# The tail of a one-layer vision tower with eight experts: ScalarE's order, its root table, and who issues the output stores

## The chip, the cores and the metric

The kernel runs on one core of one Trainium2 chip. The metric is device time in microseconds (us) of one launch, as the median of the runs of a kernel. Names of engines are those of the profile: PE (TensorE; PEld its weight load), DVE (VectorE), ACT (ScalarE), POOL (GpSimd), SP (SyncE, which only issues DMAs here). A name with a q, such as ACTq or SPq, is that engine's sequencer, which takes instructions in program order, waits for semaphores, issues DMAs, and hands work to the engine.

## The reference

Sixteen images of 3 x 96 x 96 are cut into 36 patches each; a class token goes in front, so that there are 16 x 37 = 592 tokens of width 256. What follows is, per token:

```python
h = tokens @ W.T + b + pos_embedding                  # class token in front
h = layernorm(h + causal_attention_with_rope(h))      # one head, width 256
logits = h @ gate                                     # 8 experts
weights, selected = top_k(logits, 2); weights = softmax(weights)
eo[e] = (silu(h @ w1[e]) * (h @ w3[e])) @ w2[e]       # inner width 1024
h = layernorm(h + sum over the two selected experts of weight * eo[e])
```

Everything is float32. Each token uses two of the eight experts.

## The kernel before

The tokens are kept in NG = 6 groups, five of 111 tokens (three images) and one of 37. Groups are rows of tiles: `mix[:, g, :]` is group g with a token on each partition and 256 columns.

The work runs in stages: patch embedding, attention, the first layernorm (into `h1`), routing, and then eight expert passes in the order of the experts' load, each over the tokens that chose it (208 at first, 128 in the last pass). A pass gathers its tokens, multiplies (L773 and L872 in the profile), and scatters its results to DRAM rows, one row for each token's first and one for its second choice. PE is the busiest engine through all of this.

The tail is what the change touches. Three sources have to meet for each group:

- The passes 0 to 5: their rows are read back (L459) into `y_tok`, and DVE sums them with `h1` while the last pass runs (L1352 and L1359), into `mix`.
- Pass 6 (called LATE): its rows are scattered to `late_rows` in DRAM, and SP reads them back into `late_tok`, one DMA for each group (L466). ACT multiplies them by the token's weight (L1051), and POOL adds them to `mix` (L554) and so makes `mix3`, which occupies the tile that the profile calls `resid`.
- Pass 7 (the last): PE multiplies (L887) into one PSUM bank, ACT copies the result out to `y_last` (L1045), and PE brings its rows back to the groups with a selection matrix, two matmuls for each group (L924).

Then for each group DVE adds the matmul's result, weighted, to `mix3` (L1438, called the sum below; its tile appears as `v_sb`), takes statistics (L1166 and L1171), ACT takes the root of the variance (L957), DVE inverts it (L1176), POOL computes the shift (L516), and ACT normalises groups 0 to 3 (L963) while DVE normalises groups 4 and 5 (L1203). Each engine's order is written out by hand: DVE runs sum(g), aggregate(g-1), inverse(g-2), statistics(g) and so on, and ACT runs root(0), root(1), normalise(0), root(2), normalise(1), ..., root(5). The result of a group goes out in two stores, because `parts(g)` splits it into the largest multiple of 16 rows and the rest: 96 and 15 rows for groups 0 to 4, 32 and 5 rows for group 5. SP issues all twelve, group by group (L490). Its last waits are for all stores to land.

Two things in ACT's program matter. Its order ahead of the normalisation is: copy of the selection matrix (L1040), wait for PE's last product, `y_last` copy, wait for the weights, six scalings of late rows, each with a wait for its group's read. Then comes a branch (`further_passes`), which each engine takes only if an expert had more tokens than its pass holds; its body uses the Silu function. The value for the branch is read by L360. Behind the branch come the roots:

```python
for g in range(NG + 1):
    if g < NG:
        root(g, s_mv2, s_std2)
    if g >= 1 and g - 1 not in BY_VECTOR:
        normalise(g - 1, mix2, out_sb, s_shift2, s_out)
```

Functions such as Silu and Sqrt need a table in ACT; a helper, `load_table(func, use)` (L931), runs the function on one element so that its table is loaded early. The loads themselves (ACT_TABLE_LOAD) are placed at compile time, ahead of an activation that needs them, and have its line. `finished(engine, g, ...)` makes an engine wait until group g is normalised.

Of the kernel before, what the change touches and what calls it, by code (L numbers as in the profile page):

```python
# [8 lines left out]
ACT = mybir.ActivationFunctionType  # L9
# [12 lines left out]
D = 256  # L22
# [5 lines left out]
GT = GB * T  # L28
NG = -(-B // GB)
GROUP = [min(GT, TOK - g * GT) for g in range(NG)]  # L30
E, INNER = 8, 1024
# [5 lines left out]
WIDTH = (SLOTS, SLOTS, 176, 168, 160, 156, 144, 128)  # L37
HALF_W = tuple(w // ST for w in WIDTH)
LAST = E - 1
# [13 lines left out]
REST = NG + 1 - BATCHES[1][0]  # L53
NEG = -1e30
BY_VECTOR = (NG - 2, NG - 1)
WARM = 9
GROUP_WARM, ROUTE_WARM, SELECT_WARM = 1, 4, 3

# [46 lines left out]
def vit_layer(nc, patches, tok_w, vecs, attn_w, bf, gate, w1, w3, w2, consts, out):  # L105
# [5 lines left out]
    out_rows = out.rearrange("b j d -> (b j) d")  # L111

    with ExitStack() as ctx:
        def sb(name, shape, dt=F32):
            return ctx.enter_context(nc.sbuf_tensor(name, shape, dt))

        def sem(name):
            return ctx.enter_context(nc.semaphore(name))


        bank = ctx.enter_context(nc.psum_tensor("bank", [128, 8, 512], F32))
# [91 lines left out]
        y_last = sb("y_last", [WIDTH[LAST], D])  # L213
# [18 lines left out]
        out_sb = pre  # L232
# [69 lines left out]
        s_y_mm = sem("s_y_mm")  # L302
        s_y = sem("s_y")
        s_yT_mm = sem("s_yT_mm")
        s_yr = sem("s_yr")
# [16 lines left out]
        s_out = sem("s_out")  # L322
        s_out_late = sem("s_out_late")
        s_out_dram = sem("s_out_dram")
# [33 lines left out]
        def further_passes(eng):  # L358

            return eng.If(eng.value_load(most[0:1, 0:1], min_val=0, max_val=TOK) > 0)  # L360
# [18 lines left out]
        def parts(g):  # L379

            whole = GROUP[g] // 16 * 16
            return (0, whole), (whole, GROUP[g])

        def finished(eng, g, by_scalar, by_vector):

            if g in BY_VECTOR:
                eng.wait_ge(by_vector, BY_VECTOR.index(g) + 1)
            else:
                eng.wait_ge(by_scalar, g + 1)
# [10 lines left out]
        LAST_Y_BANK = 4  # L400
# [5 lines left out]
        def _(sp):  # L406
# [79 lines left out]

            for g in range(NG):
                finished(sp, g, s_out, s_out_late)
                for p0, p1 in parts(g):
                    sp.dma_start(out_rows[g * GT + p0:g * GT + p1, :], out_sb[p0:p1, g, :]).then_inc(s_out_dram, 16)  # L490
            sp.wait_ge(s_out_dram, 16 * 2 * NG)
            sp.wait_ge(s_h1_dram, 16 * 2 * NG)
# [4 lines left out]
        def _(pool):  # L497
# [13 lines left out]
            def shifts(groups, std_inverted, done):  # L511

                for g in groups:
                    n = GROUP[g]
                    pool.wait_ge(std_inverted, g + 1)
                    pool.tensor_scalar(shift[0:n, g:g + 1], mv[0:n, g, 0:1], rstd[0:n, g:g + 1], -1.0,  # L516
                                       ALU.mult, ALU.mult).then_inc(done, 1)

            shifts(range(BY_VECTOR[0]), s_rstd, s_shift)

# [53 lines left out]

            shifts(range(BY_VECTOR[0]), s_rstd2, s_shift2)


        @block.tensor
        def _(pe):
            def keep_warm(n, banks):  # L580

                for k in range(n):
                    pe.matmul(bank[:, banks[k % len(banks)], :], warm_b[:, 0:128], warm_b[:], start=True, stop=True)  # L583

            pe.wait_ge(s_warm, 1)
            keep_warm(WARM, (7,))

# [340 lines left out]
        def _(act):  # L928
# [4 lines left out]
            def values_in(j):  # L933
                act.wait_ge(s_v_mm, j + 1)
                for g in (2 * j, 2 * j + 1):
                    n = GROUP[g]
                    last = act.activation(v_sb[0:n, g, :], bank[0:n, VALUE_BANK[j], (g % 2) * D:(g % 2 + 1) * D], ACT.Copy)
                last.then_inc(s_v, 1)
# [15 lines left out]
            def root(g, mv_ready, done):  # L954
                n = GROUP[g]
                act.wait_ge(mv_ready, g + 1)
                act.activation(std[0:n, g:g + 1], mv[0:n, g, 1:2], ACT.Sqrt, bias=eps_col[0:n, :]).then_inc(done, 1)  # L957

            def normalise(g, source, target, ready, done):

                n = GROUP[g]
                act.wait_ge(ready, g + 1)
                act.activation(target[0:n, g, :], source[0:n, g, :], ACT.Identity, scale=rstd[0:n, g:g + 1],  # L963
                               bias=shift[0:n, g:g + 1]).then_inc(done, 1)
# [22 lines left out]
            for g in range(NG + 3):  # L987
# [5 lines left out]
                if g == 2:  # L993
                    values_in(2)
                if 2 <= g < NG + 2 and g - 2 not in BY_VECTOR:
                    normalise(g - 2, pre, h1, s_shift, s_h1)
# [44 lines left out]
                                      bank[0:WIDTH[LAST], 7, :].bitcast(BF16)[:, g0 * 128:g1 * 128].rearrange("p (g c) -> p g c", c=128)[:, :, 0:n],  # L1041
                                      ACT.Copy)
            last.then_inc(s_selT, 1)
            act.wait_ge(s_y_mm, E)
            act.activation(y_last[:], bank[0:WIDTH[LAST], LAST_Y_BANK, 0:D], ACT.Copy).then_inc(s_yr, 1)  # L1045

            act.wait_ge(s_last_w, 1)
            for g in range(NG):
                n = GROUP[g]
                act.wait_ge(s_late_tok[g], 16)  # L1050
                act.activation(late_tok[0:n, g, :], late_tok[0:n, g, :], ACT.Copy, scale=last_w[0:n, 0, g:g + 1]).then_inc(s_late, 1)  # L1051

            with further_passes(act):
                all_stored(act)
# [12 lines left out]
            for g in range(NG + 1):  # L1067
                if g < NG:
                    root(g, s_mv2, s_std2)
                if g >= 1 and g - 1 not in BY_VECTOR:  # L1070
                    normalise(g - 1, mix2, out_sb, s_shift2, s_out)


        @block.vector
# [419 lines left out]
```

## Time and profile before

| | us |
|---|---|
| median of 3 runs | 193.62 (193.26 to 194.51) |
| the profiled execution, its own time | 193.47 |
| its span, first to last instruction | 191.5 |
| mean granted TensorE clock in the span, of full speed | 0.983 |

Times in the rows are from the start of the span. The profiled execution's own time is 1.97 us longer than its span; the difference lies around the span and is taken as fixed.

### The profile page before, as it was taken

What the parts mean: (1) busy time and instruction counts of PE and PEld (TensorE: products, weight loads), DVE (VectorE), ACT (ScalarE), POOL (GpSimd) and SP (SyncE); (2) the same over time, 40 slices, a digit from 0 to 9 for tenths busy, and PEclk for the clock granted to TensorE, in tenths of its full rate; (3) what the DMA queues carried; (4) which work ended last, traced back from release to release, by engine and by line L of the source; (5) the groups of instructions that cost most, each with busy time, mean ns of one, the idle gap of its engine ahead of it and who ended that gap; (6) DMA issues with size and microseconds to landing.
All of it is one profiled execution on the core that took longest, in us unless ns stands there. A gap on an engine that the chain in (4) does not pass through costs nothing.

```text
span 191.5 us, 3259 instructions
## 1 busy us (share of the span) xinstructions
PE 179.3 (94%) x1192; PEld 161.4 (84%) x1192; DVE 81.0 (42%) x321; ACT 51.3 (27%) x147; POOL 41.4 (22%) x57
## 2 busy tenths in 40 slices
PE   7989999999999999999999999999999999999810
PEld 3657788757779999999999999999999999999600
DVE  0031785587787430244035315215314213138582
ACT  3000014877011211321132042033032033043581
POOL 2000381020002212122231303403303304030460
PEclk9999999999999999999999999999999999999985
DMA  5999622223029539614951991693595594824103
GB/s 188 356 394 372 268 105 105 103 97 104 0 70 428 209 87 382 227 48 130 368 204 39 340 352 41 240 372 115 195 328 203 202 360 159 227 55 121 30 25 104
DMA packets 10921, 37.13 MB, mean 194 GB/s; under 512 B 2028, under 2 KB 5211, under 8 KB 7703
## 3 DMA queue, kind: packets, MB, share of 16 engines
q1 hardware_dynamic: 9591, 34.48, 50.0%
q0 software_dynamic: 1312, 2.42, 4.2%
q8 instruction: 10, 0.16, 0.4%
q14 instruction: 8, 0.07, 0.1%
HBM read 32.35 MB, written 4.54 MB: 193 GB/s over the span
## 4 chain that ended last, share of the span: by engine, by line
PE 85%; DMA 3%; DVE 3%; SPq 2%; ACT 2%; issue 1%; ACTq 0%; POOLq 0%; POOL 0%; DVEq 0%
PE bank L773 37%; PE bank L872 18%; PE bank L606 4%; DMA patch_sb<-patches 3%; PE bank L595 3%; PE bank L748 3%; PE bank L626 3%; PE bank L739 2%; PE bank L583 2%; PE bank L887 2%; PE bank L684 2%; PE bank L764 2%; PE bank L636 1%; PE bank L756 1%; PE bank L705 1%
## 5 line engine op out<-in xcount | busy, mean ns | idle before, releaser
L773 PE MATMUL bank<-xT,w_sb 128*128 128x208 f32 (+6 forms) x512 | 76.4, 307 | 0.2 <-DVE xT L1341 0.2
L773 PEld LDWEIGHTS bank<-xT,w_sb 128*128 128x128 f32 x512 | 73.8, 190 | 0.5 <-DVE xT L1341 0.5
L1367 DVE TENSOR_TENSOR hid<-gated,bank 128x208 f32<-128x208 f32 (+6 forms) x64 | 21.0, 329 | 76.7 <-ACT gated L1028 76.7
L872 PE MATMUL bank<-hid,w_sb 128*128 128x208 f32 (+5 forms) x224 | 35.0, 314 | 0.0
L1028 ACT ACTIVATE gated<-bank 128x208 f32<-128x208 f32 (+6 forms) x64 | 19.9, 311 | 53.3 <-PE bank L773 53.3
L872 PEld LDWEIGHTS bank<-hid,w_sb 128*128 128x128 f32 x224 | 33.1, 190 | 0.2
L527 POOL DMA_INDIRECT xg<-h_rows,tok_idx x14 | 13.8, 987 | 54.6 <-DVE tok_idx L1255 34.9
L539 POOL DMA_INDIRECT home_rows<-y_sb,home_idx x12 | 11.8, 980 | 37.5 <-issue 30.4
L1009 ACT ACTIVATE yT<-bank 128x416 f32<-128x416 f32 (+5 forms) x7 | 3.2, 462 | 38.6 <-PE bank L872 38.6
L595 PE MATMUL bank<-patch_sb,tok_w_sb 128*128 128x288 f32 x48 | 12.3, 410 | 0.9 <-DMA patch_sb<-patches 0.9
L595 PEld LDWEIGHTS bank<-patch_sb,tok_w_sb 128*128 128x128 f32 x48 | 9.0, 190 | 4.2 <-DMA patch_sb<-patches 1.9
L1249 DVE TENSOR_SCALAR sel<-cst,place_at 111x208 bf16<-111x208 f32 (+6 forms) x48 | 11.2, 304 | 0.0
L583 PE MATMUL bank<-warm_b 128*128 128x512 bf16 x26 | 8.9, 450 | 1.2 <-DVE warm_b L1084 1.2
L606 PE MATMUL bank<-hT,attn_w_sb 128*128 128x296 f32 x32 | 8.1, 412 | 0.0
L1114 DVE SCALAR_TENSOR_TENSOR rope_t<-bank,vec,cst 128x296 f32<-128x296 f32 x16 | 7.3, 520 | 1.7 <-PE bank L606 1.7
L507 POOL TENSOR_TENSOR qk<-rope_t 128x296 f32<-128x296 f32 x4 | 3.2, 812 | 21.2 <-DVE rope_t L1114 21.2
L606 PEld LDWEIGHTS bank<-hT,attn_w_sb 128*128 128x128 f32 x32 | 6.1, 190 | 1.9
L975 ACT ACTIVATE vf_w<-bank 128x512 f32<-128x512 f32 x1 | 0.6, 597 | 25.4 <-PE bank L618 25.4
L748 PEld LDWEIGHTS bank<-tid_b,sel 111*104 111x104 bf16 (+6 forms) x96 | 6.5, 119 | 0.9 <-DVE sel L1249 0.4
L748 PE MATMUL bank<-tid_b,sel 111*104 111x3 bf16 (+6 forms) x96 | 7.1, 184 | 0.1
L583 PEld LDWEIGHTS bank<-warm_b 128*128 128x128 bf16 x26 | 2.8, 121 | 3.9 <-issue 2.2
L626 PE MATMUL bank<-vf_w,hT 128*111 128x256 f32 (+1 forms) x24 | 5.9, 380 | 0.0
(137 smaller groups left out, 167.8 us busy)
## 6 DMA issues: line engine op xcount, KB each, us to landing
w_sb<-w SPq DMA_DIRECT2D x24, 1024.0 KB, 6.7
patch_sb<-patches SPq DMA_DIRECT2D x6, 288.0 KB, 5.2
home_rows<-y_sb SPq DMA_DIRECT2D x4, 304.0 KB
patch_sb<-home_rows SPq DMA_DIRECT2D x5, 224.0 KB, 4.5
attn_w_sb<-attn_w SPq DMA_DIRECT2D x1, 1024.0 KB, 8.8
tok_w_sb<-tok_w SPq DMA_DIRECT2D x3, 256.0 KB, 3.8
late_rows<-y_sb SPq DMA_DIRECT2D x2, 304.0 KB
late_tok<-late_rows SPq DMA_DIRECT2D x5, 112.0 KB, 2.2
```

What stands on the lines that cost most here:

```text
L527: pool.indirect_dma_start(xg[0:h, par, t, :], None, h1_dram[:, :], bass.IndirectOffsetOnAxis(tok_idx[0:h, par, t, :], 0)).then_inc(s_xg[pa ...
L539: pool.indirect_dma_start(rows[:, :], bass.IndirectOffsetOnAxis(home_idx[0:h, p, t, :], 0), y_sb[0:h, par, t, :], None).then_inc(s_y_dram[ ...
L583: pe.matmul(bank[:, banks[k % len(banks)], :], warm_b[:, 0:128], warm_b[:], start=True, stop=True)
L595: last = pe.matmul(bank[:, 2 * half + m, 0:HALF_P], tok_w_sb[:, k, m * 128:(m + 1) * 128], patch_sb[:, half, k, :], start=(k == 0), stop=( ...
L606: last = pe.matmul(bank[:, 4 * (1 - half) + 2 * w + eo, 0:HALF_T], attn_w_sb[:, w, k, eo * 128:(eo + 1) * 128], hT[:, k, half * HALF_T:(ha ...
L626: last = pe.matmul(bank[0:n, VALUE_BANK[g // 2], (g % 2) * D:(g % 2 + 1) * D], hT[:, k, cols(g)], vf_w[:, k, :], start=(k == 0), stop=(k = ...
L748: last = pe.matmul(bank[0:h, 7, 3 * t:3 * t + 3], sel[0:n, buf, g, t * h:(t + 1) * h], tid[0:n, g, :], start=(g == 0), stop=(g == NG - 1))
L773: last = pe.matmul(bank[:, m % 4, which * SLOTS:which * SLOTS + width], w13_sb[:, par, which, c0:c0 + 128], x[:, k, 0:width], start=(k == ...
L872: last = pe.matmul(bank[:, 4, m * w:(m + 1) * w], w2_sb[:, par, t, m * 128:(m + 1) * 128], hid[:, t, 0:w], start=(t == 0), stop=(t == MT - 1))
L1028: act.activation(gated[:, m % 2, 0:w], bank[:, m % 4, 0:w], ACT.Silu).then_inc(s_silu, 1)
L1249: last = dve.tensor_scalar(sel[:, p % 3, g, 0:w], iota[:, 0:w], place_at[:, g, p:p + 1], None, ALU.is_equal)
L1367: dve.tensor_tensor(hid[:, m, 0:w], gated[:, m % 2, 0:w], bank[:, m % 4, SLOTS:SLOTS + w], ALU.mult).then_inc(s_hid, 1)
```

## The change

ACT's six scalings of late rows, with their waits, go ahead of the wait for PE's last product and of the `y_last` copy. A call that loads the Sqrt table stands right behind that copy, ahead of the branch. The second store of each of the groups 2 to 5 (15, 15, 15 and 5 rows) is taken out of SP's list and issued by ACT at the end of its program.

```diff
+BY_SYNC = 2
...
             for g in range(NG):
                 finished(sp, g, s_out, s_out_late)
-                for p0, p1 in parts(g):
+                for p0, p1 in parts(g)[0:2 if g < BY_SYNC else 1]:
                     sp.dma_start(out_rows[g * GT + p0:g * GT + p1, :], out_sb[p0:p1, g, :]).then_inc(s_out_dram, 16)
...
             last.then_inc(s_selT, 1)
+            act.wait_ge(s_last_w, 1)
+            for g in range(NG):
+                n = GROUP[g]
+                act.wait_ge(s_late_tok[g], 16)
+                act.activation(late_tok[0:n, g, :], late_tok[0:n, g, :], ACT.Copy, scale=last_w[0:n, 0, g:g + 1]).then_inc(s_late, 1)
             act.wait_ge(s_y_mm, E)
             act.activation(y_last[:], bank[0:WIDTH[LAST], LAST_Y_BANK, 0:D], ACT.Copy).then_inc(s_yr, 1)
-
-            act.wait_ge(s_last_w, 1)
-            for g in range(NG):
-                n = GROUP[g]
-                act.wait_ge(s_late_tok[g], 16)
-                act.activation(late_tok[0:n, g, :], late_tok[0:n, g, :], ACT.Copy, scale=last_w[0:n, 0, g:g + 1]).then_inc(s_late, 1)
+            load_table(ACT.Sqrt, 2)
...
                 if g >= 1 and g - 1 not in BY_VECTOR:
                     normalise(g - 1, mix2, out_sb, s_shift2, s_out)
+            for g in range(BY_SYNC, NG):
+                finished(act, g, s_out, s_out_late)
+                p0, p1 = parts(g)[1]
+                act.dma_start(out_rows[g * GT + p0:g * GT + p1, :], out_sb[p0:p1, g, :]).then_inc(s_out_dram, 16)
```

## Rows read from the trace of the kernel before

**Rows 1.** The page, busy time of each engine over the span.

```profile
PE 179.3 (94%) x1192; PEld 161.4 (84%) x1192; DVE 81.0 (42%) x321; ACT 51.3 (27%) x147; POOL 41.4 (22%) x57
```

**Rows 2.** Chain that ended last, in order of time: start us, us, what.

```profile
175.41 3.67 PE bank L887 x16
...
179.10 0.02 ACT y_last L1045
...
180.18 1.69 ACT late_tok L1051 x4
...
181.89 1.28 ACT L957
...
183.18 0.30 ACT std L957
```

**Rows 3.** Timeline of SP, whole tail: start us, us, queue, line, DMA, count.

```profile
173.95 2.67 SPq L466 DMA_DIRECT2D late_tok<-late_rows  x6
185.00 5.17 SPq L490 DMA_DIRECT2D out<-pre  x12
```

**Rows 4.** Timeline of SP, 190 us to the end: the last store's issue.

```profile
189.85 0.32 SPq L490 DMA_DIRECT2D out<-pre  x1
```

**Rows 5.** Stretches of the tail, busy by engine, PE clock, DMA share, GB/s.

```profile
core 0: us, PE busy (x) PEld busy (x) DVE busy (x) ACT busy (x) POOL busy (x), PEclk, DMA share, GB/s
...
178.00:178.25 0.25, 0.25 (x2) 0.20 (x2) 0.25 (x1) 0.00 (x0) 0.00 (x0) 1.00 0.00 0
...
186.00:187.00 1.00, 0.00 (x0) 0.00 (x0) 0.95 (x7) 0.95 (x3) 0.26 (x1) 0.50 0.51 146
...
189.00:190.00 1.00, 0.00 (x0) 0.00 (x0) 0.00 (x0) 0.00 (x0) 0.00 (x0) 0.50 0.44 122
```

**Rows 6.** Timeline of ACT: start us, us, line, op, out<-in, count [idle before <-releaser].

```profile
175.45 0.72 ACT L1040 ACTIVATE selT<-bank 128x555 f32<-128x555 bf16 x2
179.10 0.38 ACT L1045 ACTIVATE y_last<-bank 128x256 f32<-128x256 f32 x1 [2.93 <-PE bank L887]
179.38 2.49 ACT L1051 ACTIVATE late_tok<-late_tok,last_w 111x256 f32<-111x256 f32 x6
...
184.37 0.60 ACT L963 ACTIVATE pre<-v_sb,shift,rstd 111x256 f32<-111x256 f32 x1 [0.71 <-POOL shift L516]
```

**Rows 7.** The reads of L466: time from issue to landing.

```profile
DMA to landing us min/median/max: 1.9/2.1/2.2
```

**Rows 8.** Timeline of POOL: additions of late rows, first shift.

```profile
179.96 4.13 POOL L554 TENSOR_TENSOR resid<-late_tok,mix 111x256 f32<-111x256 f32 x6 [7.54 <-ACT late_tok L1051]
184.08 0.26 POOL L516 TENSOR_SCALAR shift<-mv,rstd 111x1 f32<-111x1 f32 x1
```

**Rows 9.** Timeline of PE, 179.9 to 180.15 us: the selection's second matmul onward.

```profile
179.91 0.81 PE L924 MATMUL bank<-y_last,selT 128*111 128x256 f32 x3
```

**Rows 10.** Timeline of DVE, sums 0 and 3 to 5, inverse 0, last normalisation.

```profile
180.79 0.48 DVE L1438 SCALAR_TENSOR_TENSOR v_sb<-bank,last_w,resid 111x256 f32<-111x256 f32 x1 [1.99 <-PE bank L924]
...
183.51 0.16 DVE L1176 RECIPROCAL rstd<-std 111x1 f32<-111x1 f32 x1 [0.45 <-ACT std L957]
...
183.91 0.47 DVE L1438 SCALAR_TENSOR_TENSOR v_sb<-bank,last_w,resid 111x256 f32<-111x256 f32 x1
...
184.76 0.47 DVE L1438 SCALAR_TENSOR_TENSOR v_sb<-bank,last_w,resid 111x256 f32<-111x256 f32 x1
...
187.60 0.40 DVE L1203 TENSOR_SCALAR pre<-v_sb,mv,rstd 37x256 f32<-37x256 f32 x1
```

**Rows 11.** Groups of ACT by form: table loads and their one-element calls ahead.

```profile
L931 ACT ACT_TABLE_LOAD x3 | 3.8, 1283 | 0.8 <-PEq L1488 0.7
...
L931 ACT ACTIVATE unread<-eps_col 1x1 f32<-1x1 f32 x3 | 0.6, 202 | 0.0
```

**Rows 12.** The kernel's closing line, L113: when ACT's sequencer reached it.

```profile
L113 ACTq DRAIN x1: 567/567/567, 186.8 to 186.8; - x1
```

**Rows 13.** DMA issues of three lines: shortest, median, longest ns, first and last start.

```profile
L490 SPq DMA_DIRECT2D out<-pre x12: 322/376/466, 185.0 to 189.8; - x12
L466 SPq DMA_DIRECT2D late_tok<-late_rows x6: 314/428/433, 173.9 to 176.2; - x6
L428 SPq DMA_DIRECT2D h_rows<-y_sb x1: 1582/1582/1582, 9.6 to 9.6; - x1
```

**Rows 14.** The page, POOL's scatters: mean ns of one is the second number.

```profile
L539 POOL DMA_INDIRECT home_rows<-y_sb,home_idx x12 | 11.8, 980 | 37.5 <-issue 30.4
```

**Rows 15.** The reads of L459, beside heavier traffic: time from issue to landing.

```profile
DMA to landing us min/median/max: 2.7/4.5/4.9
```

More of the change, by code:

```diff
@@ L1043, in _ @@
             last.then_inc(s_selT, 1)
-            act.wait_ge(s_y_mm, E)
-            act.activation(y_last[:], bank[0:WIDTH[LAST], LAST_Y_BANK, 0:D], ACT.Copy).then_inc(s_yr, 1)
             act.wait_ge(s_last_w, 1)
@@ L1051, in _ @@
                 act.activation(late_tok[0:n, g, :], late_tok[0:n, g, :], ACT.Copy, scale=last_w[0:n, 0, g:g + 1]).then_inc(s_late, 1)
+            act.wait_ge(s_y_mm, E)
+            act.activation(y_last[:], bank[0:WIDTH[LAST], LAST_Y_BANK, 0:D], ACT.Copy).then_inc(s_yr, 1)
+            load_table(ACT.Sqrt, 2)
             with further_passes(act):
```

## The prediction

> **What bounds the kernel now.** I read the page's busy times first: PE is busy 94% of the span [rows 1], and nothing in the change touches the stretch where that is so. So I went to the chain of waits and followed its last 16 us [rows 2]. PE's last product ends at 179.08 (175.41 + 3.67), ACT copies it at 179.10, then the chain stays on ACT: the scalings of late rows until 181.87, a table load of 1.28 us from 181.89, the first root at 183.18. So for 4 us behind PE's end ACT sets the pace. SP's timeline comes next: the twelve stores are issued without a break from 185.00 for 5.17 us [rows 3], the last from 189.85 on [rows 4], while DVE normalises its last group at 187.60 to 188.00 [rows 10]. In that stretch the DMA engines are busy only 0.44 to 0.51 of the time [rows 5]. So the end is set by two things in a row: ACT's order until about 184, then SP's issuing. From the start of the last issue to the end of the span is 191.5 - 189.85 = 1.65 us, which I keep; the execution is 1.97 us longer than its span.
>
> **Step 1, the late rows earlier.** ACT is free from 176.17 (175.45 + 0.72) and idle for 2.93 us before the `y_last` copy [rows 6]. The reads are issued from 173.95, the last at 176.2 [rows 3, 13], and land 1.9 to 2.2 us later [rows 7]: group 0 at about 176.05, group 5 at 178.1 (no DMA is busy in 178.00 to 178.25 [rows 5]). The six scalings take 2.49 us in a row [rows 6], a pitch of 0.40 and 0.50 for the last. In their new place they follow the landings: the first from 176.2, the last from about 178.3 to 178.8. PE ends at 179.08, so the copy still starts at 179.10 and the move costs nothing, with 0.28 us of cover. If the cover goes, each us of later landing is a us on the copy.
>
> POOL's additions started at 179.96, behind the first scaled group, at 0.69 us each (4.13 for six), and kept POOL until 184.09 [rows 8]. They now run from about 176.8 to 180.9 and nobody waits for them. What is late next is PE: the first sum on DVE started at 180.79 [rows 10], because the first addition ended then. PE's second matmul for group 0 starts at 179.91 [rows 9]; with a single one's 0.38 us it ends at 180.29, so the sum can start at 180.33. That is 0.46 us.
>
> **Step 2, the table.** Before, the load waited for the scalings, root 0 ended at 183.48, inverse 0 came at 183.51 and sum 3 only at 183.91 [rows 2, 10]. Undisturbed, DVE needs 0.85 us for each group (sums 3 and 4 start at 183.91 and 184.76 [rows 10]); with sum 0 at 180.33, sum 3 could start at 182.90.
>
> Now the copy ends at 179.48; a load of 1.28 and a one-element call of 0.20 [rows 11] keep ACT until 181.0. I expect a second load. The branch's body uses Silu, so code behind it can't rely on the root table whichever way it was reached, and the load of before has the root's own line. That load takes ACT to 182.29. Root 0, wanted at 181.80, then runs from 182.30 to 182.58; inverse 0 follows at 182.63 instead of 182.52, and sum 3 starts at 183.03. Without a second load it is 182.90. DVE is thus ahead by 183.91 - 183.03 = 0.88 us (1.01 without); of this 0.42 is the stall at the inverse. The call for the table therefore brings nothing of its own: with the reordering alone a load behind the branch would have been done in time.
>
> The Trainium skill, page "ScalarE activation tables: per-element evaluation and per-set limits", section "Table sets in the compiler and the runtime", says that table loads are placed per block. The load under the root's line agrees; by the rule there are two loads now, and read the other way the sum would be 0.13 us smaller.
>
> Behind sum 3 everything keeps its distances. Shift 0 waited for POOL until 184.08 [rows 8]; it now follows its inverse at 182.85, so normalisation 0 starts at 183.14 instead of 184.37 [rows 6]. From group 1 on ACT, POOL and DVE follow DVE's 0.85 us. DVE's end moves from 188.00 to 187.12, group 0 is ready at 183.74, group 3 at 186.31, group 4 at 186.30.
>
> **Step 3, the stores.** SP's issues are 0.44 us apart ((189.85 - 185.00) / 11 [rows 3, 4]). From 183.77 on SP now issues eight. It issues as groups get ready and has its last at 187.15, right behind group 5. ACT's four come when its sequencer has handed out root 5. In the trace of before that sequencer reached the closing line at 186.8 [rows 12]; 0.88 earlier is 185.92. Groups 2 and 3 are ready at 185.47 and 186.31, so ACT issues at 185.95, 186.39, 186.83 and 187.27, if an issue costs ACT what it costs SP. The last issue moves from 189.85 to 187.27: **2.58 us less**, of which 0.88 is DVE's earlier end and 1.70 the queue's shorter lag behind it (1.85 before, 0.15 now). Behind the stores nothing is late next but their landing, whose 1.35 us until SP goes on stays inside the 1.65.
>
> ACT issued no DMA before, so its cost is bounded by the nearest rows: 0.31 us, the shortest issue of SP, and 1.58 us, the longest of three lines [rows 13]; POOL's scatters lie between with 0.98 [rows 14]. At 0.31 the last issue is the one at 187.15, 2.70 less. At 0.98 ACT's fourth starts at 185.95 + 3 x 0.98 = 188.89, 0.96 less. At 1.58 it starts at 190.69, 0.84 more. I take 0.44: the same kind of instruction with the same sizes, and SP's twelve all lie between 0.32 and 0.47 [rows 13].
>
> The Trainium skill, page "DMA: Bandwidth & Descriptors", section "Issuing engines are not separate DMA queues", says that issuing from several engines only saves the sequencer's time, usually small beside the DMA. Here that time is all there is: issues fill 5.17 us while the DMA engines are half idle; by the rule's "usually" step 3 would bring little, by the rows 1.70.
>
> **The sum.** 193.47 - 0.88 - 1.70 = 190.89 us, from the profiled execution; the median, 193.62, lies 0.15 above it, so 190.9 is 1.4% under the median. A measurement of this kernel can tell about 1%, or 1.94 us, from no change: the border is at 191.68.
>
> **Rivals.** *Issues of SP and ACT share something and come one at a time.* From 185.95 seven are left (four small ones, and the large ones of groups 3, 4 and 5): the last starts at 185.95 + 6 x 0.44 = 188.59, 1.26 less, 192.2 us. For it: nothing in the trace shows two sequencers issuing at once. Against it: SP's issues take 0.32 to 0.47 whatever their size, which looks like a sequencer's own work. The same page of the Trainium skill, section "Queues, rings and completion order", says that SP and ACT have a ring each but no descriptor generator of their own; no row of this trace shows that either way.
>
> *An issue costs ACT as much as POOL's scatters*, 0.98 us: 192.5 us. For it: nothing but the row's nearness; against it: those are another kind of transfer.
>
> *ACT's issues take the place of SP's as the bound, and dearly* (the slower side): place, ACT's queue behind root 5; price, 1.58 us each, as SP's issue of L428; it decides from 1.30 us an issue on, where 185.95 + 3 x 1.30 reaches 189.85. At 1.58 the time is 194.3 us. For it: that row exists. Against it: it is one of the three lines' nineteen issues.
>
> *The late rows land late, and the copy with them.* The reads of L459, in heavier traffic, took 4.5 us [rows 15]; at that, group 5 lands at 180.7, the copy starts at 181.2 and sum 0 at 182.45. DVE ends at 189.1 (6.66 behind sum 0, without the stall), the last store is issued at 189.25: 192.9 us. Against it: pass 6's reads run alone and agree within 0.3 us.
>
> *The change doesn't spare a table load's place* is in the forecast already; if one load suffices it is 190.8 us.
>
> **How the numbers follow.** Forecast, with or without the second load: 0.60 (own range 190.4 to 191.6). Shared issuing: 0.17. An issue of about 1 us: 0.10. Late landing: 0.06. Dear issues: 0.05. The rest, 0.02, are gains beyond the forecast. Range 190.4 to 192.6: it takes in the forecast, the shared case and the 0.98 case, and leaves out the late landing, the dear issues, and what lies half a us below the forecast. Faster by over 1% (under 191.68): the forecast, the rest, and a small part of shared issuing, 0.63. Within 1%: most of the shared and 0.98 cases and the late landing, 0.32. Slower by over 1%: dear issues, 0.05.
>
> **What would show each step.** Step 1 is right if ACT's scalings end before 179.1, the copy still starts there, and DVE's first sum starts near 180.3; wrong if the copy waits for a read. Step 2: two loads between 179.5 and 182.3, and sum 3 near 183.0; one load would put it at 182.9. Step 3: DVE's end near 187.1, SP's last issue right behind it, four issues of ACT from about 185.95, 0.44 apart, overlapping SP's; if issues on SP grow longer while ACT issues, or never overlap, the shared rival holds. The forecast is wrong if the last issue starts after 188.1, where the gain falls below 1% of the median.

## The result

The changed kernel takes 192.12 us (median of 22 runs, 191.44 to 194.77) against 193.63 us before, measured beside it in 22 runs. The ratio is 0.9931, 95% interval 0.9905 to 0.9956: about 1.3 us faster. The forecast was 190.9 us, 2.6 us faster than the profiled execution of before. The direction holds, the gain is half of what was forecast.

Executions differ by some us in what lies ahead of the tail, so tail times are told from the start of the `y_last` copy, called C. It stands at 179.10 in the profile of before, at 178.75 in that of after, and between 178.48 and 182.73 in those of the experiments. All lines of kernel.py behind the first hunk are numbered higher in the changed kernel. The ends of the spans are read to 0.01 us from the stretches shown further down, 191.54 before and 189.87 after; the forecast's end is that of before less its 2.58 us.

| from C, us | before | forecast | after |
|---|---|---|---|
| sum 0 starts | 1.69 | 1.23 | 2.09 |
| sum 3 starts | 4.81 | 3.93 | 4.65 |
| DVE's last normalisation ends | 8.90 | 8.02 | 8.74 |
| last store's issue starts | 10.75 | 8.17 | 9.16 |
| span ends | 12.44 | 9.86 | 11.12 |

The tail is 1.32 us shorter, which is the measured gain within its interval. What differs ahead of C, 0.35 us in these two executions, is not the change's: DVE's last-pass sums, the first of which starts 7.97 us ahead of C in both, already come 0.35 us earlier.

**Where the time stands now.** First ACT in the changed kernel, in order of time; the columns are those of [rows 6].

```profile
175.71 2.82 ACT L1049 ACTIVATE late_tok<-late_tok,last_w 111x256 f32<-111x256 f32 x6
178.75 0.38 ACT L1051 ACTIVATE y_last<-bank 128x256 f32<-128x256 f32 x1 [0.22 <-PE bank L888]
179.16 1.28 ACT L932 ACT_TABLE_LOAD   x1
180.45 0.20 ACT L932 ACTIVATE unread<-eps_col 1x1 f32<-1x1 f32 x1
180.66 1.28 ACT L958 ACT_TABLE_LOAD   x1
182.30 0.29 ACT L958 ACTIVATE std<-mv,eps_col 111x1 f32<-111x1 f32 x1 [0.36 <-DVE mv L1176]
```

The scalings are done when PE ends: ACT is idle for 0.22 us ahead of the copy, where it was idle for 2.93 [rows 6], and the copy is not delayed. Two loads of the same table stand behind it, with the one-element call between them. The root then waits 0.36 us for DVE's statistics: the tables are not late, DVE is.

DVE's last four last-pass sums in the kernel before:

```profile
176.91 0.48 DVE L1352 SCALAR_TENSOR_TENSOR v_sb<-patch_sb,choice_w,h 111x256 f32<-111x256 f32 x1
177.42 0.48 DVE L1359 SCALAR_TENSOR_TENSOR mix<-patch_sb,choice_w,v_sb 111x256 f32<-111x256 f32 x1
177.82 0.47 DVE L1352 SCALAR_TENSOR_TENSOR v_sb<-patch_sb,choice_w,h 37x256 f32<-37x256 f32 x1
178.33 0.48 DVE L1359 SCALAR_TENSOR_TENSOR mix<-patch_sb,choice_w,v_sb 37x256 f32<-37x256 f32 x1
```

And DVE in the changed kernel: its last-pass sums, then sum 0, sum 3 and the last normalisation.

```profile
176.16 0.48 DVE L1364 SCALAR_TENSOR_TENSOR mix<-patch_sb,choice_w,v_sb 111x256 f32<-111x256 f32 x1
176.56 0.95 DVE L1357 SCALAR_TENSOR_TENSOR v_sb<-patch_sb,choice_w,h 111x256 f32<-111x256 f32 x1
177.55 0.83 DVE L1364 SCALAR_TENSOR_TENSOR mix<-patch_sb,choice_w,v_sb 111x256 f32<-111x256 f32 x1
178.30 0.94 DVE L1357 SCALAR_TENSOR_TENSOR v_sb<-patch_sb,choice_w,h 37x256 f32<-37x256 f32 x1
...
179.28 0.83 DVE L1364 SCALAR_TENSOR_TENSOR mix<-patch_sb,choice_w,v_sb 37x256 f32<-37x256 f32 x1
180.84 0.48 DVE L1443 SCALAR_TENSOR_TENSOR v_sb<-bank,last_w,resid 111x256 f32<-111x256 f32 x1 [0.74 <-PE bank L925]
...
183.40 0.47 DVE L1443 SCALAR_TENSOR_TENSOR v_sb<-bank,last_w,resid 111x256 f32<-111x256 f32 x1
...
187.09 0.40 DVE L1208 TENSOR_SCALAR pre<-v_sb,mv,rstd 37x256 f32<-37x256 f32 x1
```

And POOL's additions in the changed kernel, which answer to [rows 8].

```profile
176.31 5.06 POOL L555 TENSOR_TENSOR resid<-late_tok,mix 111x256 f32<-111x256 f32 x6 [4.23 <-ACT late_tok L1049]
```

POOL's first addition starts inside the first sum shown, which still takes 0.48 us, as all did before. The four sums that start beside an addition, from 176.56 on, take 0.83 to 0.95 each, and the six additions take 5.06 us in place of 4.13. Sum 0 starts at 180.84, although its addition is long done and PE's second matmul for it ended near 179.94. The row puts the wait down to PE; what came between is in the rows of the line that reads the branch's value, on DVE's sequencer (start to the nearest 0.1 us). The first row is of the kernel before, the others of the changed one.

```profile
L360 DVEq TENSOR_LOAD <-most x1: 545/545/545, 178.3 to 178.3; - x1
...
L361 DVEq TENSOR_LOAD <-most x1: 543/543/543, 179.3 to 179.3; - x1
...
L361 DVEq COMPARE_BRANCH  x1: 72/72/72, 180.2 to 180.2; - x1
```

DVE's sequencer comes to the branch only when it has handed out its last sum, at 179.28 (178.33 in the kernel before, 1.30 us earlier counted from C), and sum 0 follows 1.56 us after that one's start: about 1.0 for the value and the branch, and 0.57 that no row names.

The stores in the changed kernel: SP's eight, SP's last, ACT's first and last.

```profile
184.18 3.80 SPq L491 DMA_DIRECT2D out<-pre  x8
...
187.53 0.45 SPq L491 DMA_DIRECT2D out<-pre  x1
...
186.33 0.64 ACTq L1076 DMA_DIRECT2D out<-pre  x1
...
187.91 0.31 ACTq L1076 DMA_DIRECT2D out<-pre  x1
```

SP now issues as groups come ready, and the last issue follows DVE's end by 0.42 us instead of 1.85. From the last issue to the end of the span, before and after (columns as in [rows 5]):

```profile
189.85:191.54 1.69, 0.00 (x0) 0.00 (x0) 0.00 (x0) 0.00 (x0) 0.00 (x0) 0.50 0.13 33
...
187.91:189.87 1.96, 0.00 (x0) 0.00 (x0) 0.00 (x0) 0.00 (x0) 0.00 (x0) 0.50 0.32 90
```

The prediction's 1.65 was taken from a span that is printed to 0.1 us; it is 1.69, and 1.96 now.

### The profile page after: what moved, and what is told of

Same layout as the page of the kernel before. It is cut to its first block, busy times and chain, and to the rows that moved or that the text cites. A ratio compares the mean times of both kernels' runs of the same rounds, so it can differ in the third digit from the quotient of the medians.

```text
span 189.9 us, 3261 instructions
## 1 busy us (share of the span) xinstructions
PE 180.2 (95%) x1192; PEld 162.3 (85%) x1192; DVE 82.7 (44%) x321; ACT 53.3 (28%) x149; POOL 42.4 (22%) x57
## 4 chain that ended last, share of the span: by engine, by line
PE 92%; DVE 4%; issue 1%; ACT 1%; POOLq 0%; POOL 0%; ACTq 0%; DVEq 0%
PE bank L774 37%; PE bank L873 18%; PE bank L596 7%; PE bank L607 4%; PE bank L584 4%; PE bank L749 3%; PE bank L627 3%; PE bank L740 2%; PE bank L888 2%; PE bank L685 2%; PE bank L765 2%; PE bank L637 1%; DVE v_sb L1443 1%; PE bank L757 1%; PE bank L706 1%
## 5 line engine op out<-in xcount | busy, mean ns | idle before, releaser
L596 PEld LDWEIGHTS bank<-patch_sb,tok_w_sb 128*128 128x128 f32 x48 | 9.8, 204 | 3.1 <-DMA patch_sb<-patches 0.3
L555 POOL TENSOR_TENSOR resid<-late_tok,mix 111x256 f32<-111x256 f32 (+1 forms) x6 | 5.1, 875 | 4.2 <-ACT late_tok L1049 4.2
```

Source lines behind the costliest of these rows:

```text
L596: last = pe.matmul(bank[:, 2 * half + m, 0:HALF_P], tok_w_sb[:, k, m * 128:(m + 1) * 128], patch_sb[:, half, k, :], start=(k == 0), stop=( ...
```

## The experiments

The theory after the result: POOL's additions, moved beside DVE's last-pass sums, hold those up; DVE then comes late to its branch and to sum 0, and that eats most of the 0.88 us that step 1 and step 2 should have brought. The rivals: sum 0 is held by PE or by ACT's tables; the stores share something; the reordering carries the gain.

**The additions behind the sums.** POOL waits for all six sums before its first addition.

```diff
-                pool.wait_ge(s_mix, g + 1)
+                pool.wait_ge(s_mix, NG)
```

> The changed kernel, but POOL starts its six additions only when DVE has made all six last-pass sums. C is the start of the y_last copy; in the changed kernel sum 0 stands at C+2.09, DVE's end at C+8.74 and the span's end at C+11.15. Theory A (POOL's additions and DVE's two-operand sums in SBUF hold each other up: DVE's sums took 0.83 to 0.95 us there and 0.48 before): all sums take 0.48 again, the additions 0.73 or less, sum 0 starts near C+1.23, DVE ends near C+8.0, the span ends near C+10.4; 0.7 us under the changed kernel, ratio to the kernel before about 0.989. Rival B (sum 0 is held by something else, PE's matmuls or ACT's tables): sum 0 stays near C+2.1 and the time is that of the changed kernel, ratio 0.993.

Measured: 191.56 us, ratio 0.9876 (0.9834 to 0.9918). C is at 179.41. DVE's last sum, sum 0, sum 3 and the end, and POOL's additions:

```profile
178.64 0.48 DVE L1364 SCALAR_TENSOR_TENSOR mix<-patch_sb,choice_w,v_sb 37x256 f32<-37x256 f32 x1
179.28 4.13 POOL L555 TENSOR_TENSOR resid<-late_tok,mix 111x256 f32<-111x256 f32 x6 [6.55 <-DVE mix L1364]
...
180.64 0.48 DVE L1443 SCALAR_TENSOR_TENSOR v_sb<-bank,last_w,resid 111x256 f32<-111x256 f32 x1 [1.52 <-PE bank L925]
...
183.34 0.47 DVE L1443 SCALAR_TENSOR_TENSOR v_sb<-bank,last_w,resid 111x256 f32<-111x256 f32 x1
...
187.03 0.40 DVE L1208 TENSOR_SCALAR pre<-v_sb,mv,rstd 37x256 f32<-37x256 f32 x1
```

All sums take 0.48 again, sum 0 stands at C+1.23, sum 3 at C+3.93 and DVE's end at C+8.02: the forecast's own values. The additions are back at 4.13 us although DVE is busy beside them, since its sums then have one input in PSUM, as they had before. So the 0.72 us that DVE lost in the changed kernel come from the overlap; rival B falls. The span ends at C+10.49, 0.63 us under the changed kernel.

**What of POOL's work holds DVE up.** In two kernels the additions are replaced where they stand.

```diff
-                pool.tensor_tensor(mix3[0:n, g, :], late_tok[0:n, g, :], mix[0:n, g, :], ALU.add).then_inc(s_mix3, 1)
+                pool.memset(mix3[0:n, g, :], 0.0).then_inc(s_mix3, 1)
```

> The changed kernel with POOL's six additions replaced by six fills of the same tiles, which read nothing from SBUF; the late rows and the rows of passes 0 to 5 are left out of the result. The fills overlap DVE's last-pass sums as the additions did. Theory A (what holds DVE up is POOL's reading of SBUF beside DVE's sums with two inputs there): the sums take 0.48 us, sum 0 starts at C+1.23, DVE ends near C+8.0. Rival B (any work of POOL beside them holds them up, writes too): sums of 0.8 us or more and sum 0 at C+2.1.

```diff
-                pool.tensor_tensor(mix3[0:n, g, :], late_tok[0:n, g, :], mix[0:n, g, :], ALU.add).then_inc(s_mix3, 1)
+                pool.tensor_scalar(mix3[0:n, g, :], late_tok[0:n, g, :], 1.0, None, ALU.mult).then_inc(s_mix3, 1)
```

> The changed kernel with POOL's six additions replaced by a scaling by 1 with one input, the late rows; the rows of passes 0 to 5 are left out of the result. Theory A (one input on POOL is enough to hold DVE's two-input sums up): sums above 0.48 us where they overlap, sum 0 later than C+1.23. Rival B (it takes two inputs on both engines): sums of 0.48 us and sum 0 at C+1.23.

Measured, one profiled execution of each: with the fills, POOL and DVE overlap and every sum takes 0.47 to 0.49.

```profile
176.27 1.10 POOL L555 MEMSET resid<- 111x256 f32 x3 [4.22 <-ACT late_tok L1049]
176.55 0.48 DVE L1357 SCALAR_TENSOR_TENSOR v_sb<-patch_sb,choice_w,h 111x256 f32<-111x256 f32 x1
177.07 0.48 DVE L1364 SCALAR_TENSOR_TENSOR mix<-patch_sb,choice_w,v_sb 111x256 f32<-111x256 f32 x1
```

With one input, two of the four sums that overlap take 0.61 and 0.62, the others 0.48.

```profile
176.65 5.57 POOL L555 TENSOR_SCALAR resid<-late_tok 111x256 f32<-111x256 f32 x6 [4.25 <-ACT late_tok L1049]
176.89 0.62 DVE L1357 SCALAR_TENSOR_TENSOR v_sb<-patch_sb,choice_w,h 111x256 f32<-111x256 f32 x1
177.55 0.48 DVE L1364 SCALAR_TENSOR_TENSOR mix<-patch_sb,choice_w,v_sb 111x256 f32<-111x256 f32 x1
```

It is POOL's reading that collides, not its writing: the fills cost DVE nothing, one input costs it about 0.14 on every second sum, two inputs 0.35 to 0.47 on each. Both expectations for sum 0 in the second kernel were too sharp: the sums are held up, yet by so little that sum 0 stays at C+1.22, where PE sets it. The Trainium skill, page "SBUF — State Buffer", section "Who interferes with whom", says that a DVE instruction with two inputs in SBUF contends with a GpSimd instruction that reads SBUF, and not with one that only writes it. These runs agree, except that with one input on POOL every second sum shows no loss. The same page of the Trainium skill, section "Summary: rules for kernel authors", says that the second of the two to issue blocks fully until the first has finished. That is more than is measured here: in the changed kernel five additions started 0.87 us apart (5.06 us for six, the last of them 0.72 with no sum beside it) with about one sum beside each, less than the 0.69 and 0.48 that the two take one after the other.

**No call for the table.**

```diff
-            load_table(ACT.Sqrt, 2)
```

> The changed kernel without the call that loads the root table; one load is left, behind the branch. Theory A (the call does nothing for the path, because root 0 is wanted only at C+3.5 and a load behind the branch ends by C+2.4): one table load, root 0 at the same place, span's end at C+11.15, ratio 0.993. Rival B (the two loads in a row cost something): the span ends 0.1 to 1.3 us earlier. Rival C (the call is worth something): the end is later by up to 1.3 us.

Measured: 192.41 us, ratio 0.9927 (0.9892 to 0.9962). One load is left, from C+0.93 to C+2.21, sum 0 is at C+2.09 and DVE's end at C+8.74, as with the call. The span's end is at C+11.25, 0.13 us later than with the call, and that lies in the stores behind DVE's end. The call is worth nothing in the changed kernel and costs nothing there, because DVE is late. The same line taken out of the kernel whose additions come behind the sums:

```diff
-                pool.wait_ge(s_mix, g + 1)
+                pool.wait_ge(s_mix, NG)
...
-            load_table(ACT.Sqrt, 2)
```

> The first experiment (additions behind all sums) without the call for the root table. There root 0 was wanted when the second of two loads ended, and sum 3 started at C+3.93. Theory A (with the stall at POOL gone the second load is on the path, as the prediction had it): one load from about C+0.9 to C+2.2, sum 3 at C+3.80, DVE's end at C+7.89, 0.13 us earlier; time the same within what can be measured, ratio 0.987. Rival B: the load behind the branch comes later than two loads would have ended, and DVE's end is C+8.1 or more.

Measured: 191.37 us, ratio 0.9898 (0.9861 to 0.9934). C is at 178.48; the one load and sum 3:

```profile
179.38 1.28 ACT L958 ACT_TABLE_LOAD   x1 [0.54 <-issue]
...
182.24 0.47 DVE L1442 SCALAR_TENSOR_TENSOR v_sb<-bank,last_w,resid 111x256 f32<-111x256 f32 x1
```

Sum 3 is at C+3.76 against C+3.93 with the call, and DVE's end at C+7.87 against C+8.02. So once the collision is gone, the call costs 0.15 us through its second load, as step 2 had it (0.13). The two times can't be told apart.

**One half of the change at a time.** The split of the stores alone, on the kernel before (the three hunks on the stores and nothing else of the diff):

```diff
+BY_SYNC = 2
...
-                for p0, p1 in parts(g):
+                for p0, p1 in parts(g)[0:2 if g < BY_SYNC else 1]:
...
+            for g in range(BY_SYNC, NG):
+                finished(act, g, s_out, s_out_late)
+                p0, p1 = parts(g)[1]
+                act.dma_start(out_rows[g * GT + p0:g * GT + p1, :], out_sb[p0:p1, g, :]).then_inc(s_out_dram, 16)
```

> The kernel before, with only the stores split between SP and ACT as in the change. Theory A (the split is worth more than the reordering): sum 0 and DVE's end stay at C+1.69 and C+8.9 as before, ACT's first issue comes at C+7.7 and takes 0.64, the last issue stands 0.42 behind DVE's end at C+9.3, and the span ends near C+11.3 against C+12.4 before; ratio 0.994. Rival B (the gain of the change came from ACT's order): the span ends at C+12 or later, ratio 0.998 or more. Rival D (issues of the two queues come one at a time): SP's issues grow beyond 0.47 while ACT issues.

Measured: 192.53 us, ratio 0.9943 (0.9915 to 0.997). DVE's end is at C+8.91, the last issue at C+9.27, the span's end at C+11.49. The last issue, and from it to the end:

```profile
191.32 0.31 ACTq L1076 DMA_DIRECT2D out<-pre  x1
191.32:193.54 2.22, 0.00 (x0) 0.00 (x0) 0.00 (x0) 0.00 (x0) 0.00 (x0) 0.50 0.39 112
```

Two of SP's issues beside ACT's take 0.51 and 0.48 us, beyond the 0.47 that rival D named, but they overlap ACT's and don't wait for their end. So the issues of the two queues slow each other a little, and do not come one at a time. And ACT's order and the call alone, with all stores on SP:

```diff
-BY_SYNC = 2
+BY_SYNC = NG
```

> The changed kernel with all twelve stores issued by SP again; ACT's new order and the table call stay. Theory A: DVE's sums are held up by POOL as in the changed kernel, DVE's end at C+8.74, SP's issues start at C+5.4 and run without a break, the last one starts near C+10.3, the span ends near C+11.9, 0.5 us under the kernel before; ratio 0.9975. Rival B (the reordering carries the gain): span's end near C+11.2, ratio 0.993. The distance from the last issue to the span's end is read too: 1.65 us as before, or about 2 us as in the changed kernel.

Measured: 193.62 us, ratio 0.9991 (0.9959 to 1.0022). DVE's end is at C+8.73, the last issue at C+10.33, the span's end at C+12.02:

```profile
193.06 0.32 SPq L491 DMA_DIRECT2D out<-pre  x1
193.06:194.75 1.69, 0.00 (x0) 0.00 (x0) 0.00 (x0) 0.00 (x0) 0.00 (x0) 0.50 0.13 33
```

So the split of the stores carries the gain; ACT's order alone is worth 0.42 us in its profile and nothing that the times can show. That is the order with the collision at POOL in it: with the additions behind the sums the end came at C+10.49, 1.00 us ahead of the split alone.

**The landing.** To see why the end stands further behind the last issue, ACT's four stores are left out.

```diff
-            sp.wait_ge(s_out_dram, 16 * 2 * NG)
+            sp.wait_ge(s_out_dram, 16 * (NG + BY_SYNC))
...
-            for g in range(BY_SYNC, NG):
-                finished(act, g, s_out, s_out_late)
-                p0, p1 = parts(g)[1]
-                act.dma_start(out_rows[g * GT + p0:g * GT + p1, :], out_sb[p0:p1, g, :]).then_inc(s_out_dram, 16)
```

> The changed kernel without ACT's four stores: the second parts of groups 2 to 5 are not written, and SP waits for eight stores. It asks why the span ends 2.0 to 2.2 us behind the start of the last issue where ACT issues, and 1.65 to 1.73 where SP issues all. SP's last issue should stand near C+8.75 (187.5 against 178.75 in the changed kernel). Theory A (a store from ACT's queue takes longer to be reported): the end comes 1.65 to 1.75 behind SP's last issue, at C+10.45. Rival B (the large stores stand closer together and all land later, whoever issues the small ones): the end comes 2.0 us or more behind it, near C+10.8 or later.

Measured, in one profiled execution: SP's last issue, from it to the end, and the last us of DMA activity.

```profile
188.31 0.42 SPq L491 DMA_DIRECT2D out<-pre  x1
188.31:190.28 1.97, 0.00 (x0) 0.00 (x0) 0.00 (x0) 0.00 (x0) 0.00 (x0) 0.50 0.42 116
188.50:189.50 1.00, 0.00 (x0) 0.00 (x0) 0.00 (x0) 0.00 (x0) 0.00 (x0) 0.50 0.67 187
```

The end stands 1.97 us behind the last issue, with nothing on ACT's queue, between the values that the two theories gave. But it can't decide between them, because it isn't the same store: the last one issued here is group 5's large store of 32 rows, and in the kernels before and after it is that group's small one of 5 rows. In the kernel before the large one was issued here:

```profile
189.43 0.37 SPq L490 DMA_DIRECT2D out<-pre  x1
```

Counted from the issue of that large store, the end comes 2.11 us later in the kernel before (189.43 to 191.54), 2.34 in the changed one (187.53 to 189.87) and 1.97 here. So with ACT's stores left out the end comes 0.37 us sooner behind the same store, and nothing shows that the distance grows without them. The large stores do stand closer together: the last three are issued 0.40 to 0.47 apart, where 0.9 lay between them before, and the DMA engines are busy 0.67 of the us shown, where it was 0.20 of the last 0.8 us before (190.00 to 190.80). Whether ACT's queue or the engines' load makes the 0.27 us is open. What is shown: with the same 5-row store issued last, the distance is 1.69 us in both kernels whose stores are all on SP, and 1.95 to 2.22 in those in which ACT issues it last.

**How many stores on ACT.** On the kernel without the call and with the additions behind the sums, BY_SYNC = 3 and 4 in place of 2:

```diff
-BY_SYNC = 2
+BY_SYNC = 3
```

> The experiment before (additions behind all sums, no table call) with three stores on ACT instead of four: SP issues both parts of group 2. There SP's issue of group 2's large store took 0.69 us beside ACT's first, against 0.38 alone, and ACT's first took 0.64. Theory A (issues that overlap slow each other, and ACT's first is dear because it is the first): ACT's first issue, now group 3's small one, still takes about 0.64, starts near C+7.45 when group 3 is ready; SP's issues stay below 0.5 except the one beside it; the last issue starts near C+8.4 and the span ends at C+10.4, the same as with four. Rival B (the first is dear because group 2's issue stands beside SP's): it takes about 0.4 and the end comes 0.2 earlier.

```diff
-BY_SYNC = 2
+BY_SYNC = 4
```

> The same with two stores on ACT, those of groups 4 and 5; SP issues ten. By the prices seen, SP's queue is full from group 2's on: group 5's large store is issued near C+8.7 (large and small ones of group 3, the large one of group 4 ahead of it), 0.4 later than with four on ACT, and the span ends near C+10.7; ratio 0.992. If the end stays at C+10.4, the number of stores on ACT is not what sets it, but the landing of the large ones.

Measured: three, 192.83 us, ratio 0.9953 (0.992 to 0.9985), the span's end at C+10.83; two, 192.20 us, ratio 0.9939 (0.991 to 0.9967), end at C+11.05. With four it was C+10.45, and DVE's end is C+7.87 to C+7.91 in all three. The order is that of the profiles; the times don't show it, with three above two and intervals that overlap among all three kernels. ACT's first issue took 0.64 us again, now for group 3's store, so it is not group 2's store that is dear. SP's issue of group 2's large store stood beside it here too; but in the changed kernel that one had ended (185.92 + 0.38 = 186.30) when ACT's first started at 186.33, and it took 0.64 all the same. What the kernels have in common is that it is the first. I had expected three to be as good as four: that missed, because SP's issues were not cheaper beside ACT's first, as I had noted and not added up. With three:

```profile
187.61 0.68 SPq L491 DMA_DIRECT2D out<-pre  x1
```

SP's issue of group 2's large store takes 0.68 us, its queue stays full from there on, and group 5's large store is issued at C+8.78 instead of C+8.35. With two, the expected C+8.7 came out as C+9.05 and C+10.7 as C+11.05. That issue took 0.55 there, 0.17 more than alone; the rest of the miss was in the expectation, since five of SP's usual steps of 0.44 us behind C+6.65 reach C+8.85. So in the profiles the number of stores on ACT does set the end. Of the versions tried the fastest by their medians are those with four stores on ACT and the additions behind the sums, with or without the call: about 1% under the kernel before.

## Why the prediction was half right

The sum was 2.58 us. From the profiles the tail gained 1.32, and the 1.26 between them are three terms.

- **Step 1 failed at POOL: 0.72 us.** The sentence "They now run from about 176.8 to 180.9 and nobody waits for them" is the one that was wrong. I asked who waits for the additions' result and not what runs beside them. DVE's sums were held up (0.83 to 0.95 in place of 0.48), its sequencer came 1.3 us later to the branch, and sum 0 started at C+2.09 instead of C+1.23. The trace of before could not show it at that place, since POOL's additions then lay only beside sums with an input in PSUM. With the additions moved behind the sums, sum 0, sum 3 and DVE's end fall on the forecast's values to 0.01 us. The rest of step 1 held: the copy was not delayed.
- **Step 2 held.** There are two loads, and the second costs 0.15 us when DVE is on time (forecast 0.13). In the changed kernel itself DVE's lateness hides it, and the stall at inverse 0 is gone for the same reason.
- **Step 3, the issues: 0.27 us.** The mechanism was right: the queue's lag behind DVE fell from 1.85 to 0.42, forecast 0.15. ACT's first issue started where it should by DVE's place, but took 0.64 us, not 0.44, so that the fourth started 0.42 us behind DVE's end, and not 0.15.
- **Step 3, the landing: 0.27 us.** "Behind the stores nothing is late next but their landing, whose 1.35 us until SP goes on stays" was mis-sized. From the last issue to the end are 1.96 us, where there were 1.69. Why is open: both happened at once, ACT issued the last store and the large ones came closer together.

The time that was measured, 192.12 us, lies in the stated range and next to the 192.2 of shared issuing. Both are chance: the range reached up there for two rivals that did not come, and what brought the time up there was for the most part the collision at POOL, which no rival named.

Of the rivals, that issues come one at a time is excluded: in the kernel with the additions behind the sums, SP and ACT together issue their last eight in 2.1 us (186.05 to 188.14), 0.26 each, where one at a time would take 0.44. The prediction's own sign for sharing, longer issues on SP while ACT issues, did show in part (0.66 us beside ACT's first there), so the sign was too weak to tell sharing from taking turns. An issue like POOL's scatters and dear issues on ACT did not come either. Late landing came close once: in the kernel without the call and with the additions behind the sums, the scalings ended at 178.58, 0.17 us after PE, and the copy started 0.07 us behind PE instead of 0.04. The cover of step 1 is that thin.

## What to carry to other kernels

When work moves to an idle stretch, list what runs beside it in the new place, not only who waits for it: an engine that is free may still get in the way of one that is not, and operations with both inputs in SBUF on DVE are the ones to look for beside POOL. A late instruction ahead of a branch can hold up everything behind the branch, even where the data are ready. Stores that are limited by issuing gain from a second queue, but the time from the last issue to the end grew with it here (1.69 to 1.96 us), so that is not a constant to carry over.

## What the runs showed that I had not expected

- ACT's first DMA issue takes 0.64 to 0.68 us in every kernel where ACT issues, whichever store it is, and ACT's later ones 0.27 to 0.41. An issue of SP that runs into it is stretched: the 96-row store of group 2 took 0.51 to 1.08 us there and 0.38 where ACT's first came behind it. Why was not tried.
- From the start of DVE's last sum to sum 0 are 1.56 to 1.57 us in the four kernels with the additions beside the sums and their stores or the call varied, so reading the value, the branch and what follows it look like a fixed price of this branch on DVE; in all four DVE's last sum stands at the same place, and no run moved it to try. The price was hidden before.
- A table loaded ahead of a branch was loaded again behind it, 1.28 us each, also where the branch's body is not run.
